# Graph attention layer: edge masks turned as four-bit codes instead of bytes

## What was changed

Except for the first four quarters, ScalarE makes the edge bytes (the sign of adj - 0.5, converted to an unsigned byte), seven steps ahead instead of five. VectorE folds the bytes of two quarters, in two operations once in two steps: a word then holds a four-bit code in each byte, sixteen edges in all. TensorE turns two tiles of codes once in two steps in place of four tiles a step. VectorE takes the bits out of PSUM with two operations a step, on 256 words each, into `edges` in SBUF, and the weights read bytes there. The adjacency loads are issued at other places of the same queue. Three small stores of VectorE a step become one.

```diff
--- before.py
+++ after.py
@@ -122,16 +122,19 @@
         rs = sb("rs", [P, 2])
         nm = sb("nm", [P, 2])
         nb = sb("nb", [P, 2])
-        consts = sb("consts", [P, 5])
+        code = sb("code", [P, 2, 2 * P], I32)
+        bits = sb("bits", [P, 4], I32)
+        consts = sb("consts", [P, 6])
         ok = sb("ok", [P, 2, R])
         all_ok = sb("all_ok", [P, 4])
         in_range = sb("in_range", [P, 2, STEPS, 2])
         verdict = sb("verdict", [P, 1], I32)
         ones = sb("ones", [P, P])
         g_st = sb("g_st", [P, 16])
-        spare = sb("spare", [P, 12])
-
-        ps_t = [psum(f"ps_t{i}", [P, 512]) for i in range(2)]
+        spare = sb("spare", [P, 4])
+
+        ps_c = psum("ps_c", [P, 512])
+        edges = sb("edges", [P, GR], I32)
         acc = [psum(f"acc{i}", [P, 512]) for i in range(2)]
         ps_x = psum("ps_x", [P, 512])
         ps_w = [psum(f"ps_w{i}", [P, 512]) for i in range(2)]
...
@@ -209,12 +215,18 @@
         g_s2, g_m, g_e = [adj_q[:, i].rearrange("p r j -> p (r j)").bitcast(F32) for i in (1, 2, 3)]
         g_pT = w[:, 0].rearrange("p t q -> p (t q)")[:, 0:N].rearrange("p (t q) -> p t q", t=NT)
         g_xr, g_y, g_sq, g_out = xr[:, 0, 0], yb[:, 0, 0], yb[:, 0, 1], yb[:, 1, 0]
-        g_ps_t = acc + ps_t
+        g_ps_t = acc + [ps_c, ps_w[1]]
         g_s2_dram = s1_dram.rearrange("(b g) c -> b (g c)", b=B)
 
         word_half = words[:].bitcast(F16).rearrange("p s (k h) -> p s k h", h=2)
         w_half = w[:].bitcast(F16).rearrange("p g t (i h) -> p g t h i", h=2)
         LOW, HIGH = 0, 1
+
+        bytes_of = mask[:].bitcast(U8)
+        quarters = mask[:].bitcast(I32).rearrange("p (h k w) -> p h k w", h=2, k=4)
+        codeT = ps_c[:].bitcast(I32).rearrange("p (h w) -> p h w", h=2)
+        edge_words = edges[:].rearrange("p (k w) -> p k w", k=2)
+        edge_bytes = edges[:].bitcast(U8)
         HI, LO = 0, 1
 
         block = ctx.enter_context(nc.Block())
@@ -238,9 +250,12 @@
 
                 self.split = not last or 0 <= G < GROUPS - 1
                 self.row = last and self.s == -11
-                self.first_masks = {-11: 1, -8: 2, -4: 3, -2: 4}.get(self.s) if last else None
-                self.first_quad = {-10: 0, -6: 1, -3: 2, -1: 3}.get(self.s) if last else None
-                self.mask = not last or TQ <= self.s + 5 < STEPS
+                self.first_masks = {-12: 1, -11: 2, -7: 3, -4: 4}.get(self.s) if last else None
+                self.first_fold = {-10: 0, -4: 1}.get(self.s) if last else None
+                self.first_pair = {-9: 0, -3: 1}.get(self.s) if last else None
+                self.first_quad = {-9: 0, -6: 1, -3: 2, -1: 3}.get(self.s) if last else None
+                self.fold = c % 2 == 1 and (not last or TQ <= self.s + 5 < STEPS)
+                self.mask = not last or TQ <= self.s + 7 < STEPS
 
         def wait(eng, s, value):
             if not isinstance(value, int) or value > 0:
...
@@ -312,9 +327,10 @@
                     wait(sp, xT_ps, G * 4 + 16)
                     sp.dma_start(xg[:, (gpar + 1) % 2], src).then_inc(x_in[(gpar + 1) % 2], 16)
                 for c in range(4):
-                    if not static or 0 <= G < GROUPS - 2:
-
-                        load_quad(G + 2, c, G * 4 + 4 + c + 1)
+                    X, slot = (G + 2, 3) if c == 0 else (G + 3, c - 1)
+                    if not static or G >= -1 and X < GROUPS:
+
+                        load_quad(X, slot, G * 4 + c + 8)
                     if c == 1 and (not static or -1 <= G < GROUPS - 1):
 
                         src = x_rows(G + 1)
...
@@ -431,14 +447,14 @@
                     mm = pe.transpose(ps_x[:, kb * P:(kb + 1) * P], rows[:, u // 4, u % 4, kb * P:(kb + 1) * P], ident[:])
                 mm.then_inc(xT_ps, 1)
 
-            def mask_quad(m, c):
-
-                wait(pe, mask_ok, m + 1)
-                wait(pe, w_ok, m - 1)
-                for i in range(TQ):
-                    t = c * TQ + i
-                    mm = pe.transpose(ps_t[c % 2][:, i * P:(i + 1) * P], mask[:, t * P:(t + 1) * P], ident[:])
-                mm.then_inc(maskT_ps, 1)
+            def code_pair(pair, half, unpacked):
+
+                wait(pe, code_ok, pair + 1)
+                wait(pe, edges_ok, unpacked)
+                for i in range(2):
+                    mm = pe.transpose(ps_c[:, (half * 2 + i) * P:(half * 2 + i + 1) * P],
+                                      code[:, half, i * P:(i + 1) * P].bitcast(F32), ident[:])
+                mm.then_inc(codeT_ps, 1)
 
             pe.wait_ge(x_in[0], 16)
             x_tile(0)
@@ -448,8 +464,9 @@
                 for c in range(4):
                     at = At(b, gp, gpar, c, par)
                     s, G, n, m = at.s, at.G, at.s + 16, at.s + 4
-                    if at.split:
-                        mask_quad(m, c)
+
+                    if at.split and c % 2 == 0:
+                        code_pair(at.G * 2 + 2 + c // 2, c // 2, m)
 
                     if at.xpose or at.proj:
                         wait(pe, xT_ok, n + 1)
@@ -476,8 +493,8 @@
                         for i in range(TQ):
                             mm = pe.transpose(acc[0][:, i * P:(i + 1) * P], words[:, i, 0:1].broadcast_to([P, P]), ident[:])
                         mm.then_inc(row_ps, 1)
-                    if at.first_quad is not None:
-                        mask_quad(at.first_quad, at.first_quad)
+                    if at.first_pair is not None:
+                        code_pair(at.first_pair, at.first_pair, at.first_pair * 2)
                     if at.main:
 
                         wait(pe, y_ok, s - 1 + U0)
...
@@ -600,6 +617,15 @@
                                              scale=dj[:, i:i + 1]).then_inc(hi_ok, 1)
                     if at.main and at.after_first:
                         normalise(at)
+                    if at.mask:
+
+                        slot = (c + 3) % TQ
+                        wait(act, adj_in[slot], (at.G + (c + 7) // TQ + 1) * 16)
+                        wait(act, code_ok, at.G * 2 + (c + 3) // 2 + 1)
+                        wait(act, mask_ok, s + 7)
+                        nc.scalar.activation(
+                            bytes_of[:, slot * QC * R:(slot + 1) * QC * R].rearrange("p (j r) -> p r j", r=R),
+                            adj_q[:, slot], ACT.Sign, bias=consts[:, 5:6]).then_inc(mask_ok, 1)
 
             run(act, group)
             normalise(At(B - 1, 1, 1, 3, 1), back=0)
...
@@ -699,13 +730,41 @@
                     nc.vector.scalar_tensor_tensor(out=ok[:, 1], in0=var, scalar=VAR_MAX, in1=ok[:, 1],
                                                    op0=ALU.is_lt, op1=ALU.mult)
 
-            def mask_quad(slot, group_of, c):
-
-                wait(dve, adj_in[slot], (group_of + 1) * 16)
-                nc.vector.memset(spare[:, 4 + c:5 + c], 0.0)
+            def first_mask(slot):
+
+                dve.wait_ge(adj_in[slot], 16)
                 nc.vector.tensor_scalar(
-                    mask[:].bitcast(F8)[:, slot * QC * R:(slot + 1) * QC * R].rearrange("p (j r) -> p r j", r=R),
-                    adj_q[:, slot], 0, -1.0, ALU.is_gt, ALU.mult, saturate=False).then_inc(mask_ok, 1)
+                    bytes_of[:, slot * QC * R:(slot + 1) * QC * R].rearrange("p (j r) -> p r j", r=R),
+                    adj_q[:, slot], 0, 1.0, ALU.is_gt, ALU.mult).then_inc(mask_ok, 1)
+
+            def fold(pair, half):
+
+                wait(dve, mask_ok, pair * 2 + 2)
+                nc.vector.scalar_tensor_tensor(out=quarters[:, half, 0::2], in0=quarters[:, half, 1::2],
+                                               scalar=bits[:, 1:2], in1=quarters[:, half, 0::2],
+                                               op0=ALU.logical_shift_left, op1=ALU.bitwise_or).then_inc(folded, 1)
+
+            def pack(pair, half):
+
+                wait(dve, folded, pair + 1)
+                wait(dve, codeT_ps, pair - 1)
+                nc.vector.scalar_tensor_tensor(out=code[:, half], in0=quarters[:, half, 2],
+                                               scalar=bits[:, 2:3], in1=quarters[:, half, 0],
+                                               op0=ALU.logical_shift_left, op1=ALU.bitwise_or).then_inc(code_ok, 1)
+
+            def unpack(c, pair, m):
+
+                wait(dve, codeT_ps, pair + 1)
+                wait(dve, w_ok, m)
+                for i in range(2):
+                    k = c % 2 * 2 + i
+                    if k == 0:
+                        last = nc.vector.tensor_scalar(edge_words[:, i], codeT[:, c // 2], bits[:, 0:1], None,
+                                                       ALU.bitwise_and)
+                    else:
+                        last = nc.vector.tensor_scalar(edge_words[:, i], codeT[:, c // 2], bits[:, k:k + 1], bits[:, 0:1],
+                                                       ALU.logical_shift_right, ALU.bitwise_and)
+                last.then_inc(edges_ok, 1)
 
             def neighbours(c, first):
 
```

(41 more changed lines are left out.)

## The program it belongs to

```python
Wh = jnp.einsum('bnd,od->bno', h, W)
s1 = Wh @ a1
s2 = Wh @ a2
e = jax.nn.leaky_relu(s1[:, :, None] + s2[:, None, :], negative_slope=0.2)
e = jnp.where(adj > 0, e, -9e15)
attention = jax.nn.softmax(e, axis=-1)
h_prime = jnp.einsum('bij,bjd->bid', attention, Wh)
x = _layernorm(x + h_prime, axis=-1)
```

## Baseline

| what | value |
|---|---|
| time, median of 3 runs | 899.52 us (898.82 to 899.6) |
| the profiled execution's own time | 902.0 us |
| its span | 900.1 us |
| TensorE matmul busy | 869.2 us (97%) |
| VectorE busy | 770.6 us (86%) |
| ScalarE busy | 238.6 us (27%) |
| GpSimd busy | 158.1 us (18%) |
| VectorE's mask operation (L706), x128 | 176.8 us, 1381 ns each |
| VectorE's weights (L723), x512 | 348.5 us, 744 ns each |
| TensorE's mask transposes (L440), x512 | 78.1 us |
| DMA traffic | 194.48 MB, 216 GB/s |

### One profiled run, no edit

The page is one execution under the profiler, slowest core; times in us unless marked ns, Lnnn a source line. Parts: engine busy times, 40 slices in busy tenths (PEclk is TensorE's granted clock), DMA queues, the critical chain, the costliest instruction groups (busy, mean ns, idle before and its releaser), DMA issues.

```text
span 900.1 us, 22694 instructions
## 1 busy us (share of the span) xinstructions
PE 869.2 (97%) x7700; PEld 767.7 (85%) x7700; DVE 770.6 (86%) x2005; ACT 238.6 (27%) x651; POOL 158.1 (18%) x582
## 2 busy tenths in 40 slices
PE   6699999999999999899999999989999999999996
PEld 4488888888888888788888888878888888888885
DVE  3789888998989998789898988889888998989962
ACT  5422222322223223222322223222322223211111
POOL 0002121121211211121111211211121211212122
PEclk9689999999999999999999999999999999999999
DMA  9689888998889988858987878987788997779600
GB/s 318 138 223 281 203 202 228 238 265 246 202 191 218 256 242 226 237 141 231 246 258 218 228 207 201 252 239 236 195 215 199 242 273 240 221 176 231 225 25 25
DMA packets 141030, 194.48 MB, mean 216 GB/s; under 512 B 21536, under 2 KB 71456, under 8 KB 140960
## 3 DMA queue, kind: packets, MB, share of 16 engines
q1 hardware_dynamic: 107168, 176.70, 74.0%
q10 hardware_dynamic: 33792, 16.85, 6.4%
HBM read 176.69 MB, written 16.84 MB: 215 GB/s over the span
## 4 chain that ended last, share of the span: by engine, by line
PE 94%; DVE 3%; issue 1%; ACT 1%; DMA 1%; DVEq 0%; SPq 0%; POOL 0%; POOLq 0%
PE acc L491 25%; PE acc L493 25%; PE acc L489 25%; PE ps_w L470 10%; PE ps_t L440 6%; PE ps_x L431 4%; DVE w L723 1%; DMA xg<-in_x 1%; DVE v L771 0%; DVE mask L706 0%; ACT v L599 0%; DVE xT L646 0%; ACT dj L593 0%; DVE st L683 0%; ACT qc L595 0%
## 5 line engine op out<-in xcount | busy, mean ns | idle before, releaser
L491 PE MATMUL acc<-v,w 128*128 128x257 f16 x2048 | 563.3, 275 | 0.0
L489 PE MATMUL acc<-v,w 128*128 128x257 f16 x2048 | 558.8, 273 | 0.0
L493 PE MATMUL acc<-v,w 128*128 128x257 f16 x2048 | 556.7, 272 | 0.0
L723 DVE SCALAR_TENSOR_TENSOR w<-s1r,cq,ps_t 128x512 f32<-128x512 f32 x512 | 348.5, 744 | 1.5 <-issue 1.5
L489 PEld LDWEIGHTS acc<-v,w 128*128 128x128 f16 x2048 | 198.6, 97 | 30.7
L493 PEld LDWEIGHTS acc<-v,w 128*128 128x128 f16 x2048 | 202.0, 99 | 26.3
L491 PEld LDWEIGHTS acc<-v,w 128*128 128x128 f16 x2048 | 199.2, 97 | 26.0
L706 DVE TENSOR_SCALAR mask<-adj_q 128x2048 fp8e4<-128x2048 int32 x128 | 176.8, 1381 | 0.0
L560 ACT ACTIVATE yb<-yb,nb,rs 128x256 f32<-128x256 f32 x128 | 76.9, 601 | 293.3 <-POOL nb L406 293.3
L576 ACT ACTIVATE xT<-ps_x 128x256 f16<-128x256 f32 x128 | 49.0, 383 | 309.2 <-PE ps_x L431 309.2
L399 POOL TENSOR_TENSOR ve<-mv,consts 128x1 f32<-128x1 f32 x128 | 24.5, 192 | 524.2 <-DVE mv L689 523.8
(11 more groups left out here) (57 smaller groups left out, 278.0 us busy)
## 6 DMA issues: line engine op xcount, KB each, us to landing
adj_q<-in_adj SPq DMA_DIRECT2D x128, 1024.0 KB, 10.7
xr<-in_x SPq DMA_DIRECT2D x34, 512.0 KB, 14.0
out_y<-yb ACTq DMA_DIRECT2D x32, 512.0 KB, 9.1
xg<-in_x SPq DMA_DIRECT2D x31, 512.0 KB, 5.2
s1r<-s_rows SPq DMA_DIRECT2D x31, 256.0 KB, 4.2
s_rows<-words ACTq DMA_DIRECT2D x32, 2.0 KB, 14.0
w_sb<-in_L_gnn_W SPq DMA_DIRECT2D x1, 256.0 KB, 2.7
a_sb<-in_L_gnn_a SPq DMA_DIRECT2D x1, 2.0 KB, 2.6
```

Of the source, the lines that this page charges most:

```text
L489: mm = pe.matmul(out, w_half[:, gpar, t, HIGH, c * P:(c + 1) * P], v[:, par, t, HI, 0:DV], start=(t == 0), stop=False)
L491: mm = pe.matmul(out, w_half[:, gpar, t, HIGH, c * P:(c + 1) * P], v[:, par, t, LO, 0:DV], start=False, stop=False)
L493: mm = pe.matmul(out, w_half[:, gpar, t, LOW, c * P:(c + 1) * P], v[:, par, t, HI, 0:DV], start=False, stop=(t == NT - 1))
L723: last = nc.vector.scalar_tensor_tensor(out=w[:, slot, c * TQ + j], in0=s1r[:, slot], scalar=cq[:, c % 2, j:j + 1], in1=edges[:, j * GR:(j ...
```

## Expected

TensorE bounds the kernel before, 6.64 us a step; after, a ring of 4.0 + 1.9 + 0.7 + 0.3 = 6.9 us does. Some 110 steps add 16 to 22 us, the last 15 save 5: 913 us, range 876 to 926.

## Measured

The edit cost 28.1% of the run time.

The kernel after takes 1152.22 us (median of 4 runs, 1151.32 to 1153.4) against 899.56 us before: ratio 1.281, 95% interval 1.279 to 1.283. That is 253 us slower.

The account below looks back on a forecast made before the run.

Parts of the forecast that it names:

- TensorE's saving: Mask transposes on TensorE: its step falls from 6.64 to 6.31 us, 41 us over 124 steps, giving 858.5 us.
- The ring as the new limit: Waits from ScalarE's xT through VectorE, GpSimd and normalise to the next xT: 6.8 to 6.9 us, above TensorE's step.
- the sum of the ring: Waits from xT to next xT: 4.0 + 1.9 + 0.7 + 0.3 = 6.9 us, perhaps 6.8 with overlaps.
- GpSimd's four small operations: GpSimd's scale, between VectorE's moments and ScalarE's normalise: no added time, counted within the old 4.0 us.
- The edge bytes: ScalarE's operation on 2048 elements between normalise and next xT: about 1.8 us, 1.9 with a bias operand.
- The two unpacks: VectorE's operations on 256 elements each, between residual and moments: about 0.36 us each with overlap, 0.7 us together.
- The fold and the pack: VectorE, every second step: pack 0.35 us, fold's wait moving the low part some 0.3; 0.3 us a step on average.
- The last steps: The last 15 steps, which have no xT: TensorE's 0.33 us a step are kept, -5 us.
- The other side of the forecast: Bytes or unpacks half a microsecond cheaper: waits fall below TensorE's step, full removal shows, 860 us; faster given 0.30.

## Looking back

### Why the direction was right and the size wrong

**Main cause.** The change made the kernel 253 us slower because it put work into a ring of waits that goes once around three engines a step: ScalarE's high part of `xT`, VectorE's low part, residual, unpacks and moments, GpSimd's scale, ScalarE's normalise and edge bytes, then the next high part, which stands behind them in ScalarE's fixed order. Before, the ring took 4.0 us of a step of 6.64, ScalarE then idled 2.7 us before the next high part, and TensorE set the step; now it takes 8.88 us and sets the step itself. Of the 4.9 us added, the largest piece, 2.35 us, is ScalarE's edge-byte operation between the normalise and the next high part. Moved before the normalise, with all the same work, the kernel takes 875.3 us instead of 1152.2, and is 2.9% faster than the kernel before.

**TensorE's saving: right, but not all of it arrives.** Four mask transposes a step become two in two steps, forecast as 6.64 us falling to 6.31, 41 us in all and 858.5 us if nothing else set the step. With the edge bytes moved before the normalise and the unpacked bits in PSUM, undisturbed steps take 6.31 us and TensorE's busy time falls by 38.9 us. The kernel still takes 873.65 us, since TensorE idles 9.2 us more: 5.0 us in the first 60 us, 4.1 us in two stretches in mid-run whose cause is open.

**The ring as the new limit: right.** The prediction named it, in its order, and put it at 6.8 to 6.9 us, above TensorE's old and new step. It took 8.88 us. The step of the prediction that failed is the sum of the ring; its terms, forecast and measured:

- GpSimd's four small operations: carried over unchanged within the 4.0 us of the old ring; they went from 1.13 to 2.23 us, +1.1 us. This is the large miss. The description of the change says that the bits go to SBUF: the weights then read two SBUF tensors on VectorE just while GpSimd works on SBUF, and the prediction gave that no price. With the bits alone put in PSUM GpSimd is back at 1.12 us and the kernel took 1028.8 us, 123 us less.
- The edge bytes: forecast 1.9 us by ScalarE's rows at 2 and 512 elements, whose outputs are contiguous; the operation measured 2.58 us, and from the normalise's end to the next high part of `xT` it is 459.61 - 457.26 = 2.35 us, +0.45 us. Written contiguously the operation takes 1.99 us and the kernel 65 us less. The Trainium skill, "ScalarE: Activation LUTs", section "What ACT_TABLE_LOAD costs", gives 280 ns + 0.833 ns an element for an operation with a bias operand, about 1990 ns at 2048: the contiguous run agrees with 1987 ns, the strided one (2577 ns) does not.
- The two unpacks: forecast 0.7 us, measured 461.64 - 460.79 = 0.85 us, +0.15 us.
- The fold and the pack: forecast 0.3 us a step on average. In the step that has them the low part starts 0.83 us after the high part instead of 0.38, and the residual 0.73 us after the low part instead of 0.34. That is 0.84 us every second step, 0.4 us a step, +0.1 us.
- In the step that stores a finished group, ScalarE waits for its own normalise before the store, and the bytes behind that store start 0.76 us late: 22.7 us in 30 such steps of some 120, +0.2 us a step. The prediction had left it out.

Together +2.0 us on 6.9, against 8.88 measured. Over the run it adds up: the first normalise starts 2.8 us later (66.4 against 63.6 us), the 111 steps from there take 981.0 us instead of 742.5, and the last 16 take 97.3 us instead of 89.2, which is the 249.4 us by which the span grew.

**The last steps: wrong.** The prediction gave the last 15 steps, which have no `xT`, back to TensorE and booked 5 us less. They took 8 us more. The edge bytes still stand behind the normalise there, and every second step VectorE's fold waits for them (3.08 us in the step at 1051 us), and with it residual, moments and the next normalise: the ring closes by the fold. With the bytes moved before the normalise and the bits in PSUM the last 16 steps took 84.8 us, 4.3 less than before.

**The two runs do not add up, and need not.** Moving the bytes gives 277 us and freeing GpSimd 123 us, together more than the 253 lost: the first brings the ring down to TensorE's step, and below that a shorter ring gives nothing. With both, the kernel is at most 1.6 us faster than with the bytes moved alone.

**The other side of the forecast.** It said that half a microsecond less in the bytes or the unpacks would bring 860 us. The 0.6 us saved by contiguous bytes brought 1087 us: with a ring at 8.88 us the 6.31 of TensorE lay far off. The range's error is the same as the sum's: each term was taken from a row measured in other conditions (another output stride, another partner on the memory), and all misses within the ring went one way.

**What was not the cause.** VectorE's own work is hardly more (770.6 to 785.7 us busy). TensorE's granted clock was 0.90 over the run; it sat idle before the code transposes of every second step, 183.1 us in 60 waits, 4.3 us at most. This is TensorE after such a wait (weight loads left out):

```profile
453.33 0.44 PE L455 MATMUL ps_c<-ident,code 128*128 128x128 f32 x2 [4.08 <-DVE edges L765]
...
455.01 0.42 PE L506 MATMUL acc<-v,w 128*128 128x257 f16 x1
455.23 0.42 PE L508 MATMUL acc<-v,w 128*128 128x257 f16 x1
```

The matmuls follow at 0.21 us, and at 0.11 us again from 458 us on, but the ring does not wait for them: `xT` starts when ScalarE's bytes end, and TensorE is 4% of the chain. With the bytes moved before the normalise the clock is 0.98 to 1.00 from 60 us on. Contention where the ring has time to spare costs nothing that can be measured: with the kernel before made to read its edges from SBUF, GpSimd is held up by 0.7 us a step and the time is the same, ratio 0.9997 (0.9985 to 1.001).

### What to carry to other kernels

Where an engine with much idle time gets new work, ask between which two of its instructions it goes and whether a ring of waits passes there: the same 2.6 us of ScalarE work made the kernel 277 us slower behind the normalise than before it, where the engine was waiting anyhow. Sum such a ring instruction by instruction, and compare what it has to spare with what is added; the terms that decided here were those carried over from before without asking whether they stay as they are. When an operand moves from PSUM to SBUF, look which engines run at the same moment on SBUF, and whether their operations stand in the ring.

### What the runs showed of the hardware

GpSimd's operations on one element a partition last 0.19 us, and on average 0.58 us (the first and the last of the four) when VectorE is making 128x512 weights from two SBUF tensors (0.75 us each); the power goes from 0.55 to 0.85 us. With one of the two in PSUM the hold-up is gone (0.19 and 0.55 us). VectorE is hardly slowed: a weight tile takes 744 to 747 ns either way. The Trainium skill, "SBUF — State Buffer", section "SBUF: two separate sides", says that a VectorE operation with two SBUF inputs and a GpSimd operation that reads SBUF lock a shared pair of ports for a whole instruction, and the other one waits; the runs agree, in that the hold-up comes and goes with the place of `edges` alone.

Which of the two waits is a matter of hundredths of a microsecond. These are VectorE's weights and GpSimd's first operation, in the kernel before with its edges read from SBUF and then in the kernel after:

```profile
449.59 2.76 DVE L723 SCALAR_TENSOR_TENSOR w<-s1r,cq,mask 128x512 f32<-128x512 f32 x4
449.63 0.19 POOL L399 TENSOR_TENSOR ve<-mv,consts 128x1 f32<-128x1 f32 x1
...
453.83 2.74 DVE L780 SCALAR_TENSOR_TENSOR w<-s1r,cq,edges 128x512 f32<-128x512 f32 x4
453.91 0.72 POOL L415 TENSOR_TENSOR ve<-mv,consts 128x1 f32<-128x1 f32 x1 [7.49 <-DVE mv L720]
```

Started 0.03 to 0.05 us behind the start of the tile, the GpSimd operation is not held up in any of 72 cases, and VectorE's first tile takes 0.78 us instead of the 0.75 of the kernel before. Started 0.08 us behind it, it takes 0.72 us in all of 72, and started 0.16 us behind it, 0.61 to 0.62 us: both end some 0.8 us after the tile's start, just after the tile does. That is why the first operation mostly escaped in the one kernel and not in the other.

A ScalarE operation of 128x2048 from int32 to bytes takes 2.58 us when it writes every fourth byte and 1.99 us when it writes them one behind the other. Taking a bit out of 256 words in PSUM costs VectorE 0.48 us with one operation and 0.54 us with shift and mask together.
